# Three more du*B products on GpSimd, and a du product for the first unit, in a one-core Mamba and mixture-of-experts layer

## The chip, the cores and the metric

One core of one Trainium2 chip runs the whole layer. The metric is the device time of one execution in microseconds (us). Engine names in the rows are those of the profiler: PE is TensorE's matmul, PEld its weight load, DVE is VectorE, ACT is ScalarE, POOL is GpSimd, SP is SyncE, which here only issues transfers.

## The reference

The input is x of shape (4, 32, 32, 64): four sequences of 1,024 tokens with 64 channels. A Mamba block (128 inner channels, 16 states) is added to x, and a routed expert layer (8 experts, one for each token) is added to the result. The part that matters here is the selective scan of one sequence:

```
dA = exp(d_t[..., None] * A)                      # 16 states n, A is one column for each
h  = dA * h + (d_t * u_t)[..., None] * B_t        # recurrence along the 1,024 tokens
y  = einsum('bdn,bn->bd', h, C_t)                 # sum over the 16 states
```

With the 128 inner channels on the partitions, each state n of a sequence is a row operation on 128 x 1024: a decay Exp(A[n]*delta), a product du*B[n] with du = delta*u, a scan, a product h*C[n], and a sum over n.

## The kernel before

The work is cut into units: v = 0, 1, 2 are the first three sequences, v = 3 (CARRY) is the first 768 tokens of the fourth, v = 4 (LAST) its last 256 tokens. In each unit the loop runs over 16 states n, and a state of a unit is written (v, n) below. All engines run the same loop, each in its own written order, and meet by semaphores. For a state:

- ScalarE computes the decay with an Exp into one of three buffers of `dA` (`decay`, L709).
- VectorE multiplies du, which lies in PSUM as `Cp`, by the row B[n], which a transfer has spread over all partitions in `bsb`, into PSUM `Bp` (`drive`, L1289), and then scans into one of three buffers of `h` (`scan`, L1330).
- GpSimd multiplies h by the row C[n] in `csb` into `prod` (L532), and TensorE adds `prod` to the sum `Yp` with an identity matmul (L996).
- SyncE brings the rows B and C through four buffers each, `bsb` and `csb`: a row of state n+4 is asked for when the drive or the product of state n has freed its buffer, in one fixed order of issue.

For the states in the list POOLED, (v, 2) and (v, 5) of units 1 to 3, it goes another way. GpSimd makes du*B in place in `bsb` (its own `drive`, L583, from a copy of du in `te`), two states ahead of its product h*C. VectorE's drive of that state is left out. The decay of that state goes to PSUM `Bp`, which is free because no drive is in it, in two half rows (`decay_pooled`, L719): the first half may start when the first half of the scan of state n-1 has been read, the second when all of that scan is done. For that the scans of state n-1 and of state n are each cut in two halves (SPLIT). On ScalarE, `decay_pooled` of state n stands in iteration n-1, behind the whole-row decay of state n+1 and ahead of `back` and `front` of that iteration:

```
if n + 2 < 16 and (v, n + 2) not in POOLED:
    decay(v, n + 2)
if (v, n + 1) in POOLED:
    decay_pooled(v, n + 1)
```

Between the states, each engine does small steps of two other stages: `front(v + 1, n)` prepares the next sequence (norm, convolution, delta, du), and `back(v - 1, n)` finishes the sequence before (gate, projections, norms, routing). On ScalarE `front` has the four copies to `xnT` in iteration 0 (L646, L648), one half of the convolution's output in iteration 3 (L654), and in iteration 4 the block of Silu functions with a table load ahead of it and one behind it (L658 to L660, L639), called the Silu block below. `back` has the squares in iteration 2, the inverse root and the norm `n2` in iteration 3 (L736 to L755), and the copy `bT` (L760) in iteration 4. That copy needs a transposition by TensorE (L1028), which itself waits for `n2` and, in TensorE's order, for the copy of L654. On VectorE `front` has one masked copy (`copy_predicated`, L1282) in iteration 11.

Ahead of unit 0 VectorE computes du into `Cp` (L1458). There is no copy of du in `te` then, which is written for unit v+1 in iteration 13 of unit v (L549). GpSimd scales the rest of the normalised input there (`rest`, L523), which TensorE transposes for `xnT` of sequence 1.

Of the kernel before, what the change touches and what calls it, by code (L numbers as in the profile page):

```python
# [5 lines left out]
ALU = mybir.AluOpType  # L6
# [30 lines left out]
UNITS = [(b, 0, T) for b in range(B - 1)] + [(B - 1, 0, T - LT), (B - 1, T - LT, LT)]  # L37
V = len(UNITS)
LAST, CARRY = V - 1, V - 2
# [3 lines left out]
SENDS = {2: {1: [(0, 0)], 2: [(0, 1)], 4: [(0, 2)], 6: [(0, 3)]},  # L43
         3: {0: [(0, 4)], 1: [(0, 5)], 2: [(0, 6)], 4: [(0, 7)], **{5 + t: [(1, t)] for t in range(T)}}}
CSLOTS = 4
POOLED = [(v, n) for v in range(1, LAST) for n in (2, 5)]
SPLIT = [(v, n + i) for v, n in POOLED for i in (-1, 0)]


# [17 lines left out]
def metaformer_layer(nc, x, ln_g, ln_b, in_proj_w, conv_w, conv_b, x_proj_w, dt_proj_w, dt_proj_b, A_log,  # L67
# [7 lines left out]
    with ExitStack() as ctx:  # L75
        def sb(name, shape, dt=F32):
            return ctx.enter_context(nc.sbuf_tensor(name, shape, dt))
# [63 lines left out]
        u = sb("u", [P, 2, L])  # L141
        sz = sb("sz", [P, 2, L])
        delta = sb("delta", [P, 2, L])
# [10 lines left out]
        te = sb("te", [P, L])  # L154
# [81 lines left out]
             "f_dt f_am f_abs f_exp f_one f_ln f_sq f_less f_high f_pick f_delta f_dus f_du").split())  # L236

        s_mul, s_dA, s_scan, s_pP, s_sum, s_hl = map(sem, "s_mul s_dA s_scan s_pP s_sum s_hl".split())
        p_bx, p_dA, p_half = map(sem, "p_bx p_dA p_half".split())

        (b_yg, b_op, b_sq, b_y2, b_rs, b_n2, b_tr, b_n2T, b_pr, b_t1, b_tr3, b_h3T, b_lg, b_cg, b_rs3,
         b_lgt, b_h3, b_ld, b_ex, b_oh, b_base, b_acc, b_pos, b_prb, b_ids, b_idx, b_dve, b_dve2, b_dve3, b_res,
# [12 lines left out]
        def at(buf, b):  # L255

            return buf[:, b % 2, :]
# [8 lines left out]
        def over(col, n):  # L266

            return col.unsqueeze(2).broadcast_to([P, col.shape[1], n])
# [49 lines left out]
        def span(v):  # L318

            return slice(UNITS[v][1] * P, (UNITS[v][1] + UNITS[v][2]) * P)  # L320
# [49 lines left out]
        def _(sp):  # L370
# [60 lines left out]
            for v in range(LAST):  # L431
# [3 lines left out]
                for n in range(N):  # L435
# [11 lines left out]
                    if v == CARRY and n == 7:  # L447
                        sp.wait_ge(p_bx, len(POOLED))
                    if v == CARRY and n == 4:
# [23 lines left out]
        def _(pool):  # L473
            po = nc.gpsimd
# [44 lines left out]
            pool.wait_ge(g_rel, 1)  # L519
            pool.wait_ge(f_exp, 2)  # L520
            po.tensor_tensor(trel[:, :], trel[:, :], ex[:, :], ALU.add).then_inc(f_high, 1)
            pool.wait_ge(n_root, 1)
            po.tensor_tensor(rest, rest, over(fs[:, 5, T:B * T], C), ALU.mult).then_inc(n_z, 1)  # L523

# [9 lines left out]
            def front(f, n):  # L534
                if n == 9:
                    pool.wait_ge(f_ln, f + 1)
                    po.tensor_tensor(tabs[:, :], yt_free[:, :], tabs[:, :], ALU.subtract).then_inc(f_less, 1)
                if n == 7:
                    pool.wait_ge(f_exp, f + 2)
                    po.tensor_tensor(trel[:, :], trel[:, :], ex[:, :], ALU.add).then_inc(f_high, 1)  # L540
                if n == 12:
                    pool.wait_ge(f_pick, f + 1)
                    pool.wait_ge(f_high, f + 1)
                    if f >= 2:
                        pool.wait_ge(s_dA, N * (f - 1))
                    po.tensor_tensor(at(delta, f), trel[:, :], tabs[:, :], ALU.subtract).then_inc(f_delta, 1)
                if n == 13:
                    pool.wait_ge(f_delta, f + 1)
                    po.tensor_tensor(te[:, :], at(delta, f), at(u, f), ALU.mult).then_inc(f_dus, 1)  # L549
# [27 lines left out]

            def drive(v, n):
                k, c = N * v + n, span(v)
                pool.wait_ge(f_dus, UNITS[v][0])  # L580
                pool.wait_ge(b_in[k % CSLOTS], 16 * (k // CSLOTS + 1))
                row = bsb[:, k % CSLOTS, c]
                po.tensor_tensor(row, te[:, c], row, ALU.mult).then_inc(p_bx, 1)  # L583

            last_slot = po.to_reg(E * CAP - 1)
            for v in range(LAST):
                for n in range(16):
                    for w, t in SENDS.get(v, {}).get(n, ()):
                        scatter(w, t, t + 1)
                    if v:  # L590
                        back(v - 1, n)
                    if v + 1 < B:
                        front(v + 1, n)
                    if (v, n + 2) in POOLED:
                        drive(v, n + 2)
                    scan(v, n)
# [38 lines left out]
        def _(act):  # L635
# [5 lines left out]
            def front(f, n):  # L641
# [45 lines left out]
                if n == 8:  # L687
                    ac.activation(yt_free[:, :], yt_free[:, :], ACT.Copy, bias=-1.0).then_inc(f_ln, 1)
                    act.wait_ge(p_bx, sum(x < f for x, _ in POOLED))
                    ac.activation(te[:, :], ex[:, :], ACT.Square, scale=0.5 ** 0.5)  # L690
# [14 lines left out]
            def decay(v, n):  # L705
                k, c = N * v + n, span(v)
                if k >= 3:
                    act.wait_ge(s_scan, k - 2)
                ac.activation(dA[:, k % 3, c], at(delta, UNITS[v][0])[:, c], ACT.Exp,  # L709
                              scale=aneg[:, n:n + 1]).then_inc(s_dA, 2 if (v, n - 1) in POOLED else 1)  # L710

# [135 lines left out]
            for v in range(LAST):  # L847
# [5 lines left out]
                for n in range(16):  # L853
                    if n + 2 < 16 and (v, n + 2) not in POOLED:
                        decay(v, n + 2)
# [717 lines left out]
```

## Time and profile before

| what | value |
|---|---|
| median of 3 runs | 380.88 us (379.95 to 381.01) |
| the profiled execution | 380.34 us |
| its span, first to last instruction | 378.6 us |
| VectorE busy | 308.0 us, 81% of the span |
| GpSimd busy | 279.5 us, 74% |
| TensorE busy | 294.3 us, 78% |
| ScalarE busy | 232.6 us, 61% |

The profiled execution lies 0.54 us below the median of the runs, and 1.74 us of its time lie outside the span. The busy shares are means over the whole span. Unit 0 runs from 31.7 to 92.0 us in the span, unit 1 from 92.0 to 154.9, and in these two VectorE is busy for 58.5 of 60.3 us and for 59.8 of 62.9 us.

### The profile page before, as it was taken

How to read it: one execution, taken by the hardware profiler on the slowest of the kernel's cores; microseconds unless marked ns; L12 is line 12 of the kernel's file. 1: busy time of each engine (PE TensorE's matmuls, PEld its weight loads, DVE VectorE, ACT ScalarE, POOL GpSimd, SP SyncE). 2: the span in 40 equal slices, each digit the busy share in tenths (PEclk: the TensorE clock that was granted, in tenths of full speed). 3: DMA queues.
4: the chain of work that ended last, by engine and by line, in shares of the span. 5: the costliest groups of instructions: out<-in, count | busy, mean ns of one | idle time of the engine just before them, and what ended most of it. 6: DMA issues, size and time to landing. Idle time of an engine off the chain costs nothing.

```text
span 378.6 us, 4354 instructions
## 1 busy us (share of the span) xinstructions
PE 294.3 (78%) x1257; PEld 175.1 (46%) x1257; DVE 308.0 (81%) x360; ACT 232.6 (61%) x519; POOL 279.5 (74%) x200
## 2 busy tenths in 40 slices
PE   7831888847989896997889696679987679999940
PEld 3311333212635352553436263346565457888930
DVE  5799999999998999999999989899997126765820
ACT  4455989514788984688898329747654235565320
POOL 3445669888885899889699989599987605477771
PEclk9985799999998999899999789898999769999985
DMA  4879999988996997959978676999940090000000
GB/s 97 154 217 329 323 322 318 299 264 259 208 306 236 410 363 286 267 163 336 364 208 331 206 224 173 349 267 364 186 90 13 19 279 7 4 24 15 19 13 0
DMA packets 48626, 78.68 MB, mean 208 GB/s; under 512 B 16210, under 2 KB 31373, under 8 KB 48602
## 3 DMA queue, kind: packets, MB, share of 16 engines
q1 hardware_dynamic: 46362, 76.54, 65.2%
q0 software_dynamic: 2240, 1.86, 1.6%
q8 instruction: 10, 0.16, 0.2%
q14 instruction: 14, 0.11, 0.1%
HBM read 72.30 MB, written 7.54 MB: 211 GB/s over the span
## 4 chain that ended last, share of the span: by engine, by line
DVE 51%; issue 14%; POOL 13%; PE 11%; DMA 4%; ACT 3%; DVEq 1%; POOLq 0%; SPq 0%; ACTq 0%
DVE h L1330 31%; DVE Bp L1289 14%; POOL out_dram L627 7%; PE Yp L996 4%; POOL prod L532 3%; POOL slots L574 2%; DMA bsb<-bc_rows 2%; PE Cp L1165 2%; PE Bp L1179 1%; POOL h L603 1%; DMA csb<-slots 1%; DMA xs_in<-in_x_dram 1%; DVE h L1445 1%; PE Yp L1220 1%; PE Bp L1154 1%
## 5 line engine op out<-in xcount | busy, mean ns | idle before, releaser
L532 POOL TENSOR_TENSOR prod<-h,csb 128x1024 f32<-128x1024 f32 (+1 forms) x64 | 143.8, 2256 | 19.7 <-DVE h L1330 8.7
L996 PE MATMUL Yp<-prod,ident 128*128 128x512 f32 (+1 forms) x256 | 123.2, 616 | 14.9 <-POOL prod L532 14.6
L1330 DVE TENSOR_TENSOR_SCAN h<-dA,Bp 128x1024 f32<-128x1024 f32 (+2 forms) x58 | 119.7, 2064 | 5.1 <-POOL prod L532 1.4
L996 PEld LDWEIGHTS Yp<-prod,ident 128*128 128x128 f32 x256 | 49.6, 206 | 75.2 <-issue 49.0
L709 ACT ACTIVATE dA<-delta,aneg 128x1024 f32<-128x1024 f32 (+1 forms) x58 | 62.9, 1092 | 19.8 <-DVE h L1330 15.6
L1289 DVE TENSOR_TENSOR Bp<-Cp,bsb 128x1024 f32<-128x1024 f32 (+1 forms) x58 | 67.7, 1168 | 3.4 <-DMA bsb<-bc_rows 1.2
L627 POOL DMA_INDIRECT out_dram<-dA,csb x30 | 30.1, 1002 | 27.6 <-DVE dA L1521 19.4
L574 POOL DMA_INDIRECT slots<-rows_,slot x30 | 30.2, 1008 | 9.8 <-issue 5.1
L1165 PE MATMUL Cp<-prod,w1s 128*128 128x384 f32 (+1 forms) x64 | 21.2, 454 | 0.0
L1507 DVE TENSOR_TENSOR dA<-Bp,b2s 128x320 f32<-128x320 f32 (+1 forms) x8 | 3.8, 475 | 18.9 <-PE Bp L1179 18.9
L1179 PEld LDWEIGHTS Bp<-w2s,prod 128*128 128x128 f32 x152 | 18.1, 192 | 2.0 <-issue 0.4
L1179 PE MATMUL Bp<-w2s,prod 128*128 128x64 f32 x152 | 18.0, 273 | 0.2 <-ACT prod L900 0.2
L907 ACT ACTIVATE bsb<-Yp,b1c 128x256 f32<-128x256 f32 x16 | 7.6, 474 | 13.8 <-PE Yp L1196 13.8
L583 POOL TENSOR_TENSOR bsb<-te,bsb 128x1024 f32<-128x1024 f32 (+1 forms) x6 | 13.1, 2180 | 1.7 <-DMA bsb<-bc_rows 1.7
L719 ACT ACTIVATE Bp<-delta,aneg 128x512 f32<-128x512 f32 (+1 forms) x12 | 7.9, 656 | 10.2 <-DVE h L1330 10.1
L1165 PEld LDWEIGHTS Cp<-prod,w1s 128*128 128x128 f32 x64 | 11.4, 199 | 3.6 <-issue 0.9
L890 ACT ACTIVATE prod<-Bp 64x384 f32<-64x384 f32 (+1 forms) x16 | 6.8, 427 | 9.5 <-PE Bp L1154 9.2
L627 POOL DMA_INDIRECT out_dram<-dA,bsb x10 | 9.8, 984 | 3.0 <-issue 3.0
L703 ACT ACTIVATE Cp<-te 128x1024 f32<-128x1024 f32 x3 | 3.1, 1028 | 14.0 <-DVE Bp L1289 14.0
L540 POOL TENSOR_TENSOR trel<-trel,ex 128x1024 f32<-128x1024 f32 x3 | 7.1, 2374 | 5.9 <-ACT ex L681 5.9
L975 PE MATMUL M<-u,wdt 128*128 128x512 f32 x12 | 7.5, 710 | 5.0 <-ACT u L659 3.8
L948 PE MATMUL M<-ident,fz 128*64 128x128 f32 x24 | 4.0, 321 | 9.5 <-issue 9.5
(289 smaller groups left out, 596.2 us busy)
## 6 DMA issues: line engine op xcount, KB each, us to landing
bsb<-bc_rows SPq DMA_DIRECT2D x48, 512.0 KB, 5.7
csb<-bc_rows SPq DMA_DIRECT2D x48, 512.0 KB, 6.0
bsb<-bc_rows SPq DMA_DIRECT2D x16, 384.0 KB, 5.5
csb<-bc_rows SPq DMA_DIRECT2D x16, 384.0 KB, 5.8
csb<-slots SPq DMA_DIRECT2D x6, 325.0 KB, 5.2
slots<-fill SPq DMA_DIRECT2D x1, 1300.0 KB, 8.9
slots<-fill SPq DMA_DIRECT2D x10, 130.0 KB, 5.9
bcs<-bc_rows SPq DMA_DIRECT2D x2, 512.0 KB, 11.8
```

Of the source, the lines that this page charges most:

```text
L532: po.tensor_tensor(prod[:, k % 4, c], h[:, k % 3, c], csb[:, k % CSLOTS, c], ALU.mult).then_inc(s_pP, 1)
L574: po.indirect_dma_start(slots_dram[:, :], bass.IndirectOffsetOnAxis(ap=slot[:, v % 2, t:t + 1], axis=0), rows(v)[:, t, :], None, bounds_ch ...
L583: po.tensor_tensor(row, te[:, c], row, ALU.mult).then_inc(p_bx, 1)
L627: po.indirect_dma_start(out_rows, bass.IndirectOffsetOnAxis(ap=xe[e][:, k, R_ID:R_ID + 1].bitcast(I32), axis=0), yo[:, e % 2, k, :], None, ...
L709: ac.activation(dA[:, k % 3, c], at(delta, UNITS[v][0])[:, c], ACT.Exp, scale=aneg[:, n:n + 1]).then_inc(s_dA, 2 if (v, n - 1) in POOLED e ...
L719: ac.activation(Bp[:, c], at(delta, UNITS[v][0])[:, c], ACT.Exp, scale=aneg[:, n:n + 1]).then_inc(p_dA, 1)
L907: ac.activation(hid[:, j % 2, :], Yp[:, j % 2 * HALF:j % 2 * HALF + LW], ACT.Relu, bias=b1c[:, j:j + 1]).then_inc(d_hid, 1)
L996: ins = te_.matmul(Yp[:, c], idn, prod[:, k % 4, c], start=False, stop=(n == 15), skip_group_check=True)
L1165: te_.matmul(Cp[:, k * HALF:k * HALF + (k1 - k0) * P], w1s[:, e, k * P:(k + 1) * P], xT[:, e % 2, k0 * P:k1 * P], start=True, stop=True).t ...
L1179: ins = te_.matmul(turned_down(i)[:, (k - k0) * C:(k - k0 + 1) * C], part[:, e % 2, k * P:(k + 1) * P], w2s[:, e, x, :], start=(x == 0), s ...
L1289: ve.tensor_tensor(Bp[:, span(v)], Cp[:, span(v)], bsb[:, k % CSLOTS, span(v)], ALU.mult).then_inc(s_mul, 2 if (v, n - 1) in POOLED else 1)
L1330: ins = ve.tensor_tensor_scan(h[:, k % 3, c], decays, drives, h[:, k % 3, c.start - 1:c.start] if i else 0.0, ALU.mult, ALU.add)
```

## The change

The list POOLED takes in (0, 2) and (0, 5) in unit 0, and in unit 1 it holds the states 2, 4 and 6 in place of 2 and 5. Since `te` holds no du in unit 0, GpSimd computes one for it between two of its steps ahead of the unit, and its drives of unit 0 wait for that product.

```diff
-POOLED = [(v, n) for v in range(1, LAST) for n in (2, 5)]
+POOLED = [(v, n) for v, states in enumerate(((2, 5), (2, 4, 6), (2, 5), (2, 5))) for n in states]
...
             po.tensor_tensor(trel[:, :], trel[:, :], ex[:, :], ALU.add).then_inc(f_high, 1)
+            pool.wait_ge(f_du, 1)
+            po.tensor_tensor(te[:, :], at(delta, 0), at(u, 0), ALU.mult).then_inc(p_du, 1)
             pool.wait_ge(n_root, 1)
             po.tensor_tensor(rest, rest, over(fs[:, 5, T:B * T], C), ALU.mult).then_inc(n_z, 1)
...
             def drive(v, n):
                 k, c = N * v + n, span(v)
-                pool.wait_ge(f_dus, UNITS[v][0])
+                if v == 0:
+                    pool.wait_ge(p_du, 1)
+                else:
+                    pool.wait_ge(f_dus, UNITS[v][0])
```

The diff adds lines, so that a line L709 of before is L714 after, L719 is L724, and L646 to L660 are L651 to L665. The list moves instructions on ScalarE in two places.

The first place is ScalarE's order at the start of unit 0, from the decay of (0, 2) on. Before (dA is a whole-row decay):

```order
L709 ACTIVATE dA<-delta,aneg 128x1024
L646 ACTIVATE xnT<-M,bcol,gcol 64x512
L648 ACTIVATE xnT<-M,bcol,gcol 64x512
L646 ACTIVATE xnT<-M,bcol,gcol 64x512
L648 ACTIVATE xnT<-M,bcol,gcol 64x512
L709 ACTIVATE dA<-delta,aneg 128x1024 x2
L672 ACTIVATE w1s<-ident 8x2048
L709 ACTIVATE dA<-delta,aneg 128x1024
L654 ACTIVATE u<-M,cb 128x512
L709 ACTIVATE dA<-delta,aneg 128x1024
L658 ACT_TABLE_LOAD
```

After, the same stretch (Bp is a pooled decay, in two halves):

```order
L651 ACTIVATE xnT<-M,bcol,gcol 64x512
L653 ACTIVATE xnT<-M,bcol,gcol 64x512
L651 ACTIVATE xnT<-M,bcol,gcol 64x512
L653 ACTIVATE xnT<-M,bcol,gcol 64x512
L714 ACTIVATE dA<-delta,aneg 128x1024
L724 ACTIVATE Bp<-delta,aneg 128x512 x2
L714 ACTIVATE dA<-delta,aneg 128x1024
L677 ACTIVATE w1s<-ident 8x2048
L659 ACTIVATE u<-M,cb 128x512
L714 ACTIVATE dA<-delta,aneg 128x1024
L724 ACTIVATE Bp<-delta,aneg 128x512 x2
L663 ACT_TABLE_LOAD
```

The decay of (0, 2) has gone from ahead of the four copies to `xnT` to behind them and behind the decay of (0, 3); that of (0, 5) stands right ahead of the Silu block.

The second place is ScalarE's order in unit 1, from the squares of iteration 2 on. Before:

```order
L748 ACTIVATE y<-M 128x512
L736 ACTIVATE bs<-bs,eps 128x8
L738 ACTIVATE bs<-bs 128x8
L755 ACTIVATE n<-y,bs 128x64 x8
L654 ACTIVATE u<-M,cb 128x512
L709 ACTIVATE dA<-delta,aneg 128x1024
L719 ACTIVATE Bp<-delta,aneg 128x512 x2
L760 ACTIVATE bT<-M 65x512
L658 ACT_TABLE_LOAD
```

After, to the end of the Silu block (the pooled decays are those of (1, 4) and of (1, 6)):

```order
L714 ACTIVATE dA<-delta,aneg 128x1024
L724 ACTIVATE Bp<-delta,aneg 128x512 x2
L741 ACTIVATE bs<-bs,eps 128x8
L743 ACTIVATE bs<-bs 128x8
L760 ACTIVATE n<-y,bs 128x64 x8
L659 ACTIVATE u<-M,cb 128x512
L765 ACTIVATE bT<-M 65x512
L663 ACT_TABLE_LOAD
...
L644 ACT_TABLE_LOAD
L714 ACTIVATE dA<-delta,aneg 128x1024
L724 ACTIVATE Bp<-delta,aneg 128x512 x2
```

The pooled decay of (1, 5) stood behind the norm and ahead of `bT` and the Silu block. That of (1, 4) now stands ahead of the inverse root and the norm, and that of (1, 6) behind the whole Silu block and behind the decay of (1, 7).

## Rows read from the trace of the kernel before

**Rows 1.** The page's chain that ended last, shares of the span by engine.
```profile
DVE 51%; issue 14%; POOL 13%; PE 11%; DMA 4%; ACT 3%; DVEq 1%; POOLq 0%; SPq 0%; ACTq 0%
```
**Rows 2.** Waits of VectorE, 31 to 160 us: total, times, longest in us.
```profile
DVE Bp L1289 <- DMA bsb<-bc_rows: 1.2, 1, 1.2
```
**Rows 3.** Timeline of VectorE, unit 0: start and duration in us, then the instruction.
```profile
28.86 1.23 DVE L1458 TENSOR_TENSOR Cp<-delta,u 128x1024 f32<-128x1024 f32 x1
...
35.25 1.23 DVE L1289 TENSOR_TENSOR Bp<-Cp,bsb 128x1024 f32<-128x1024 f32 x1
...
42.42 1.23 DVE L1289 TENSOR_TENSOR Bp<-Cp,bsb 128x1024 f32<-128x1024 f32 x1
...
46.06 1.23 DVE L1289 TENSOR_TENSOR Bp<-Cp,bsb 128x1024 f32<-128x1024 f32 x1
...
53.35 1.23 DVE L1289 TENSOR_TENSOR Bp<-Cp,bsb 128x1024 f32<-128x1024 f32 x1
```
**Rows 4.** Timeline of VectorE, unit 1, around its two pooled states.
```profile
103.04 1.23 DVE L1289 TENSOR_TENSOR Bp<-Cp,bsb 128x1024 f32<-128x1024 f32 x1
...
106.69 1.23 DVE L1289 TENSOR_TENSOR Bp<-Cp,bsb 128x1024 f32<-128x1024 f32 x1
...
110.46 1.20 DVE L1330 TENSOR_TENSOR_SCAN h<-Bp,bsb 128x512 f32<-128x512 f32 x1
...
113.14 1.23 DVE L1289 TENSOR_TENSOR Bp<-Cp,bsb 128x1024 f32<-128x1024 f32 x1
```
**Rows 5.** Timeline of GpSimd: the step `rest`, and a drive of unit 1.
```profile
32.47 2.76 POOL L523 TENSOR_TENSOR fz<-fz,fs 128x1536 f32<-128x1536 f32 x1 [8.68 <-ACT fs L845]
...
94.36 2.35 POOL L583 TENSOR_TENSOR bsb<-te,bsb 128x1024 f32<-128x1024 f32 x1
```
**Rows 6.** Timeline of ScalarE, start of unit 0.
```profile
32.30 1.13 ACT L709 ACTIVATE dA<-delta,aneg 128x1024 f32<-128x1024 f32 x1
36.41 0.78 ACT L646 ACTIVATE xnT<-M,bcol,gcol 64x512 f32<-64x512 f32 x1 [2.97 <-PE M L948]
...
39.58 2.19 ACT L709 ACTIVATE dA<-delta,aneg 128x1024 f32<-128x1024 f32 x2
```
**Rows 7.** Timeline of ScalarE, unit 1, iterations 3 to 5.
```profile
104.20 0.35 ACT L736 ACTIVATE bs<-bs,eps 128x8 f32<-128x8 f32 x1
...
106.84 0.67 ACT L654 ACTIVATE u<-M,cb 128x512 f32<-128x512 f32 x1
...
110.58 0.69 ACT L719 ACTIVATE Bp<-delta,aneg 128x512 f32<-128x512 f32 x1 [0.62 <-DVE h L1330]
111.21 0.58 ACT L760 ACTIVATE bT<-M 65x512 f32<-65x512 f32 x1
111.85 1.28 ACT L658 ACT_TABLE_LOAD   x1
...
116.61 1.15 ACT L709 ACTIVATE dA<-delta,aneg 128x1024 f32<-128x1024 f32 x1
```
**Rows 8.** Timeline of TensorE, unit 1: the transpositions ahead of `bT`.
```profile
108.77 0.60 PE L1028 MATMUL M<-ident,n 128*65 128x128 f32 x4
```
**Rows 9.** Timeline of VectorE, unit 1: the drives of (1, 7) and (1, 8).
```profile
116.78 1.23 DVE L1289 TENSOR_TENSOR Bp<-Cp,bsb 128x1024 f32<-128x1024 f32 x1
...
121.55 1.23 DVE L1289 TENSOR_TENSOR Bp<-Cp,bsb 128x1024 f32<-128x1024 f32 x1 [1.17 <-DMA bsb<-bc_rows]
```
**Rows 10.** Timeline of SyncE's queue: issues of B rows (1, 5) and (1, 6).
```profile
96.91 0.32 SPq L409 DMA_DIRECT2D bsb<-bc_rows  x1
...
104.30 0.32 SPq L409 DMA_DIRECT2D bsb<-bc_rows  x1
```
**Rows 11.** Timeline of GpSimd: its drive of (1, 5), which waited for that row.
```profile
107.17 2.37 POOL L583 TENSOR_TENSOR bsb<-te,bsb 128x1024 f32<-128x1024 f32 x1 [1.72 <-DMA bsb<-bc_rows]
```
**Rows 12.** Masked copies: one ahead of unit 0 (timeline), three in the units (by line, ns).
```profile
26.28 1.29 DVE L1452 COPY_PREDICATED tabs<-small,te 128x1024 f32<-128x1024 uint8 x1
...
L1282 DVE COPY_PREDICATED tabs<-small,te x3: 1482/2289/2469, 76.4 to 199.6; 128x1024 f32<-128x1024 uint8 x3
```

More of the change, by code:

```diff
@@ L238, in metaformer_layer @@
         s_mul, s_dA, s_scan, s_pP, s_sum, s_hl = map(sem, "s_mul s_dA s_scan s_pP s_sum s_hl".split())
-        p_bx, p_dA, p_half = map(sem, "p_bx p_dA p_half".split())
+        p_bx, p_dA, p_half, p_du = map(sem, "p_bx p_dA p_half p_du".split())
         (b_yg, b_op, b_sq, b_y2, b_rs, b_n2, b_tr, b_n2T, b_pr, b_t1, b_tr3, b_h3T, b_lg, b_cg, b_rs3,
```

## The prediction

> **What bounds the kernel now.** I read the page's chain first: VectorE carries half of it [rows 1]. The chain mixes stages, so I looked next at what VectorE waits for in the two units that the change touches. From 31 to 160 us there is one wait, of 1.2 us, for a B row [rows 2]. So in units 0 and 1 the time is VectorE's queue: what comes off it is gained, and what makes it wait is lost, one for one, as long as the rest keeps up. Then the timelines give the price of a state. An ordinary one takes (53.35 - 46.06) / 2 = 3.64 us [rows 3]. A split state and the pooled one behind it take together, from drive to drive, 113.14 - 106.69 = 6.45 us, against 7.29 us for two ordinary ones [rows 3, 4]. A product moved to GpSimd is thus worth 0.84 us, not the whole 1.23 us of the drive, if its two operands are there in time: du*B from GpSimd, and the decay in PSUM from ScalarE. VectorE asks for both 110.46 - 106.69 = 3.77 us after the drive of the state before, and the next drive starts 2.68 us after the pooled scan has started (113.14 - 110.46) [rows 4]. The question for each added product is who delivers by then.
>
> **The du product on GpSimd.** VectorE has du's inputs ready and its own du done at 28.86 + 1.23 = 30.1 us [rows 3]. No product of this du by GpSimd is in the trace; the nearest row is its drive of the same shape, 2.35 us, and the bound above is the 2.76 us of the longer `rest` [rows 5]. So it runs to about 32.5 us. `rest`, behind it in GpSimd's queue, started at 32.47 us after 8.68 us of idleness, since ScalarE's roots came only then [rows 5]. The new product fits into that gap and costs nothing; at 2.76 us it would push `rest` by 0.4 us.
>
> **GpSimd's products in unit 0.** `rest` ends at 35.2 us; the drive of (0, 2) follows, to 37.6 us. VectorE wants it at 35.25 + 3.77 = 39.0 us: in time, by 1.4 us. The product h*C of (0, 0) starts 2.3 us later than it did, but an ordinary state gives GpSimd 3.64 us for 2.35 us of work, so the backlog is worked off by two states. Nothing here costs.
>
> **The decay of (0, 2).** Before, ScalarE had it done at 32.30 + 1.13 = 33.4 us, ahead of the copies to `xnT` [rows 6]. Now it is behind them, as the order shows. The copies can't start before `rest` is transposed; they take ScalarE from 36.41 to 39.58 us, and the decay of (0, 3) comes next [rows 6]. The two decays there take 2.19 us with the second 1.15 us long, so the second starts 1.04 us after the first: the first half row starts at 40.6 us and takes 0.69 us [rows 6, 7]. With 0.1 us for the hand-over VectorE scans at 41.4 us, where 39.0 us was due: a wait of 2.4 us that no trace row of before has. The drive of (0, 3) comes at 41.4 + 2.68 = 44.08 us against 42.42 us [rows 3]: **+1.66 us**. Bounds: -0.84 us if the halves were ready, and +2.06 us with the 0.4 us from above.
>
> **The decay of (0, 5).** It stands ahead of the Silu block, as that of (1, 5) did. The price is that of a pair: **-0.84 us**. It sends the Silu block later, behind the pooled decay. What is late next is the decay of (0, 7). The drive of (0, 4) comes at 46.06 + 1.66 = 47.7 us, the second half Exp 3.77 us on, at 51.5 us, to 52.2 us; the block takes 116.61 - 111.85 = 4.76 us [rows 7], the decay 1.15 us: done at 58.1 us. Its scan is due at 47.7 + 6.45 + 3.64 + 1.3 = 59.1 us, the last term being a drive of 1.23 us and a hand-over. That leaves 1.0 us of cover; beyond it each us would be lost.
>
> **Unit 1, state 4 for state 5.** On the clock of before (all of unit 1 moves with VectorE), the drive of (1, 3) starts at 103.04 us [rows 4]. The pair (3, 4) costs the same 6.45 us as (4, 5) did: 0 against before. The drive of (1, 5) is then at 109.49 us.
>
> **Unit 1, the third product.** VectorE wants the decay of (1, 6) at 109.49 + 3.77 = 113.26 us. ScalarE's way there goes through five steps. The second half row of (1, 4) starts when the scan of (1, 3) is done, 110.58 - 106.69 = 3.89 us after its drive, at 106.93 us, and the next step starts 0.63 us on [rows 4, 7]: 107.56 us. The root, the norm and the convolution's copy took 104.20 to 106.84 + 0.67, or 3.31 us [rows 7]: 110.87 us. TensorE waits for that copy and transposes in 0.60 us [rows 8]: with two hand-overs of 0.06 us, `bT` starts at 111.6 us. From `bT` to the decay of (1, 7) it is 116.61 - 111.21 = 5.40 us, the Silu block among it [rows 7]: 117.0 us. The decay of (1, 7) holds ScalarE for 1.04 us and the first half of (1, 6) for 0.69 us: VectorE scans at 118.8 us, 5.5 us late. The drive of (1, 7) comes at 118.8 + 2.68 = 121.48 us and that of (1, 8) 3.64 us on, at 125.12 us. Before, that one came at 121.55 us, with its 1.17 us of waiting for a B row [rows 9], which the delay covers. **+3.57 us** (also 5.5 - 0.84 - 1.17, but for rounding). The bounds of this term are -0.84 us, if everything were in time and the row came as much earlier, and the whole +3.57 us.
>
> **GpSimd's drive of (1, 6)** needs the B row that was issued at 104.30 us. Its landing is not shown; the one issued at 96.91 us had GpSimd wait until 107.17 us, 10.26 us after issue [rows 10, 11]. As slow, it would land at 114.6 us, and the drive would be done at 117.0 us, still ahead of 118.8 us. It costs nothing because ScalarE is later.
>
> **The masked copy.** It takes 1.29 us when GpSimd is idle, and 1.48, 2.29 and 2.47 us in the units [rows 12], where GpSimd's products of 2.35 us run. That of unit 1 met GpSimd well. All of GpSimd's work now lies otherwise to it. I take the mean of the three, 2.08 us, for unit 1: **+0.6 us**. The ends are 1.29 us and 1.29 + 2.35 = 3.64 us for each, -2.4 to +4.7 us in all. The Trainium skill ("SBUF — State Buffer", Who interferes with whom) says that a VectorE instruction with two SBUF inputs and a GpSimd instruction that reads SBUF share one read port, and the second waits for all of the first. By that rule a copy caught right behind the start of a product takes the 3.64 us, and unit 1 alone would lose 2.2 us instead of 0.6; the rows so far show at most 2.47 us.
>
> **The sum.** 1.66 - 0.84 + 3.57 + 0.6 = +5.0 us. Behind unit 1 everything follows from VectorE, so nothing gives this back. On the profiled execution's 380.34 us that makes 385.3 us, 1.3% more; against the median of the runs, 0.54 us higher, it would be 385.8 us. I stay with 385.3 us.
>
> **The rivals.** *It gains, as three more products should.* If ScalarE had both decays ready (for (0, 2) it would have to get past the copies 2.4 us sooner, for (1, 6) 5.5 us sooner), unit 0 would gain 1.68 us; in unit 1 the drive of (1, 8) would only wait longer for its B row, so 378.7 us. For it: ScalarE is busy for 61% of the time only. Against it: idle time elsewhere does not move an instruction ahead in its queue. 0.07. *Only the row counts in unit 1.* If the Silu block came earlier, the slow B row of (1, 6) would hold its scan to 117.0 us: +1.8 us there, 382.9 us with the copies as before. 0.07. *The copies lose all that they can*, +4.7 us in place of +0.6: 389.4 us. GpSimd would have to start a product just ahead of each of the three; in the trace this happened fully to none. 0.09. *The stalls are short*, about 2 us instead of 5.5 us in unit 1, so that they and the gains cancel: about 380.5 us. For it: TensorE and ScalarE may reorder their waits against each other in a way that I did not follow. 0.05. The forecast itself has 0.72; its own range, with the copies from -2.4 to +2.7 us, is 382.3 to 387.4 us.
>
> **The numbers.** The range 382.0 to 388.0 us takes in the forecast, the second rival and part of the third. A measurement of this kernel can tell about 0.3% (1.1 us) from no change. Faster than that has the 0.07 of the first rival, within it the 0.05 of the fourth, slower 0.88.
>
> **What would show it.** In the profile after: VectorE idle for about 2.4 us ahead of the pooled scan of (0, 2) and 5.5 us ahead of that of (1, 6), both released by ScalarE's half-row Exp; no wait for B rows at the drive of (1, 8); the du product inside GpSimd's gap; the drive of (0, 3) 1.66 us later than before, and that of (0, 6) 0.8 us. A scan of (1, 6) released by GpSimd would speak for the row; unit 0 ending earlier than before would make the first step wrong, and the prediction with it.

## The result

The change makes the kernel slower: 388.5 us against 380.69 us (medians of 10 runs each), a ratio of 1.0204 with a 95% interval of 1.0165 to 1.0243. That is 7.8 us, with 6.3 to 9.3 us as the interval; whether it is more or less than 2%, the interval leaves open. The direction was forecast, the size was not: 385.3 us, with a range that ended at 388.0 us.

The profiled execution of the changed kernel took 390.18 us, with a span of 388.4 us; it is 1.7 us above the median of its runs. In the chain of the profile's page VectorE gives up 10 points, and ScalarE takes 10% where it had 3% [rows 1]:

```profile
DVE 41%; issue 17%; POOL 14%; PE 13%; ACT 10%; DMA 2%; DVEq 1%; ACTq 1%; POOLq 0%; SPq 0%
```

VectorE's waits from 31 to 165 us (total, times, longest in us) show where this comes from. The wait for a B row [rows 2] is gone, and two waits for ScalarE's half-row decays have come:

```profile
DVE h L1335 <- ACT Bp L724: 7.8, 2, 5.5
DVE Bp L1294 <- issue: 0.3, 1, 0.3
```

VectorE's timeline has both at their places, and the masked copies of units 0 and 1 (start and duration in us, then the instruction; in brackets the idle time before it and what ended it):

```profile
41.36 1.22 DVE L1335 TENSOR_TENSOR_SCAN h<-Bp,bsb 128x512 f32<-128x512 f32 x1 [2.37 <-ACT Bp L724]
...
44.06 1.23 DVE L1294 TENSOR_TENSOR Bp<-Cp,bsb 128x1024 f32<-128x1024 f32 x1
...
54.16 1.23 DVE L1294 TENSOR_TENSOR Bp<-Cp,bsb 128x1024 f32<-128x1024 f32 x1
...
77.16 3.37 DVE L1287 COPY_PREDICATED tabs<-small,te 128x1024 f32<-128x1024 uint8 x1
...
93.71 1.23 DVE L1294 TENSOR_TENSOR Bp<-Cp,bsb 128x1024 f32<-128x1024 f32 x1
...
120.51 1.22 DVE L1335 TENSOR_TENSOR_SCAN h<-Bp,bsb 128x512 f32<-128x512 f32 x1 [5.46 <-ACT Bp L724]
...
126.85 1.23 DVE L1294 TENSOR_TENSOR Bp<-Cp,bsb 128x1024 f32<-128x1024 f32 x1
...
142.97 3.23 DVE L1287 COPY_PREDICATED tabs<-small,te 128x1024 f32<-128x1024 uint8 x1
```

Read against before: the drive of (0, 3) has gone from 42.42 to 44.06 us, that of (0, 6) from 53.35 to 54.16 us [rows 3], the first of unit 1 from 92.01 to 93.71 us, that of (1, 8) from 121.55 to 126.85 us [rows 9]. The copies took 3.37 and 3.23 us, the third one 3.28 us, where they had taken 1.48 to 2.47 us [rows 12].

ScalarE's timeline shows why the scans waited. The two halves of (0, 2) come behind the copies to `xnT` and a decay (compare [rows 6]), and the halves of (1, 6) behind `bT`, the Silu block and a decay (compare [rows 7]):

```profile
39.53 1.15 ACT L714 ACTIVATE dA<-delta,aneg 128x1024 f32<-128x1024 f32 x1
40.59 1.28 ACT L724 ACTIVATE Bp<-delta,aneg 128x512 f32<-128x512 f32 x2
...
52.36 1.28 ACT L663 ACT_TABLE_LOAD   x1
...
113.24 0.59 ACT L765 ACTIVATE bT<-M 65x512 f32<-65x512 f32 x1 [0.74 <-PE M L1033]
...
118.65 1.15 ACT L714 ACTIVATE dA<-delta,aneg 128x1024 f32<-128x1024 f32 x1
119.70 1.28 ACT L724 ACTIVATE Bp<-delta,aneg 128x512 f32<-128x512 f32 x2
```

GpSimd's timeline has the du product in its gap, `rest` at its old time [rows 5], and the drive of (1, 6) at once, with no wait for its row:

```profile
30.12 2.35 POOL L523 TENSOR_TENSOR te<-delta,u 128x1024 f32<-128x1024 f32 x1 [6.39 <-DVE Cp L1463]
32.42 2.76 POOL L525 TENSOR_TENSOR fz<-fz,fs 128x1536 f32<-128x1536 f32 x1
...
63.11 2.37 POOL L542 TENSOR_TENSOR trel<-trel,ex 128x1024 f32<-128x1024 f32 x1 [2.84 <-ACT ex L686]
...
72.38 6.98 POOL L534 TENSOR_TENSOR prod<-h,csb 128x1024 f32<-128x1024 f32 x3
...
111.53 2.35 POOL L588 TENSOR_TENSOR bsb<-te,bsb 128x1024 f32<-128x1024 f32 x1
```

The line at 72.38 us explains the copy of 3.37 us. These are three products back to back: the third starts at about 77.0 us, 0.15 us before VectorE issues the copy, and ends at 79.36 us. The copy ends at 80.53 us, 1.17 us later. It waited for the rest of the product. The kernel before had shown the same in its copy of unit 0, which was issued 1.04 us behind the start of a product, and ended 1.15 us after its end at 77.67 us:

```profile
75.31 2.36 POOL L532 TENSOR_TENSOR prod<-h,csb 128x1024 f32<-128x1024 f32 x1 [0.91 <-issue]
...
76.35 2.47 DVE L1282 COPY_PREDICATED tabs<-small,te 128x1024 f32<-128x1024 uint8 x1
```

### The profile page after: what moved, and what is told of

The parts are those of the page before. It is cut to its first block, busy times and chain, and to the rows that moved or that the text cites. A ratio compares the mean times of both kernels' runs of the same rounds, so it can differ in the third digit from the quotient of the medians.

```text
span 388.4 us, 4370 instructions
## 1 busy us (share of the span) xinstructions
PE 305.1 (79%) x1257; PEld 181.2 (47%) x1257; DVE 309.1 (80%) x363; ACT 233.4 (60%) x522; POOL 287.3 (74%) x204
## 4 chain that ended last, share of the span: by engine, by line
DVE 41%; issue 17%; POOL 14%; PE 13%; ACT 10%; DMA 2%; DVEq 1%; ACTq 1%; POOLq 0%; SPq 0%
DVE h L1335 25%; DVE Bp L1294 9%; POOL out_dram L632 6%; POOL prod L534 4%; ACT dA L714 3%; POOL slots L576 3%; PE Yp L1001 2%; PE Cp L1170 2%; PE Yp L1225 2%; PE M L1041 1%; PE Bp L1184 1%; POOL h L608 1%; ACT Bp L724 1%; DMA csb<-slots 1%; DMA xs_in<-in_x_dram 1%
## 5 line engine op out<-in xcount | busy, mean ns | idle before, releaser
L1335 DVE TENSOR_TENSOR_SCAN h<-dA,Bp 128x1024 f32<-128x1024 f32 (+2 forms) x55 | 109.7, 1994 | 5.2 <-POOL prod L534 1.6
L714 ACT ACTIVATE dA<-delta,aneg 128x1024 f32<-128x1024 f32 (+1 forms) x55 | 59.7, 1092 | 20.0 <-DVE h L1335 15.9
L1294 DVE TENSOR_TENSOR Bp<-Cp,bsb 128x1024 f32<-128x1024 f32 (+1 forms) x55 | 64.0, 1164 | 2.7 <-issue 0.3
L588 POOL TENSOR_TENSOR bsb<-te,bsb 128x1024 f32<-128x1024 f32 (+1 forms) x9 | 20.1, 2238 | 0.0
L724 ACT ACTIVATE Bp<-delta,aneg 128x512 f32<-128x512 f32 (+1 forms) x18 | 11.8, 664 | 11.2 <-DVE h L1335 11.0
L1335 DVE TENSOR_TENSOR_SCAN h<-Bp,bsb 128x512 f32<-128x512 f32 x9 | 10.9, 1209 | 8.0 <-ACT Bp L724 7.8
L980 PE MATMUL M<-u,wdt 128*128 128x512 f32 x12 | 8.5, 801 | 7.3 <-ACT u L664 5.6
L1225 PE MATMUL Yp<-h,ident 128*128 128x256 f32 x32 | 10.9, 485 | 2.5 <-POOL h L608 2.5
```

The source lines that it names most:

```text
L724: ac.activation(Bp[:, c], at(delta, UNITS[v][0])[:, c], ACT.Exp, scale=aneg[:, n:n + 1]).then_inc(p_dA, 1)
L1225: ins = te_.matmul(Yp[:, c], idn, h[:, ring(p // 2), (p % 2 * 2 + i) * LW:(p % 2 * 2 + i + 1) * LW], start=False, stop=(p == 7 and i == 1) ...
L1294: ve.tensor_tensor(Bp[:, span(v)], Cp[:, span(v)], bsb[:, k % CSLOTS, span(v)], ALU.mult).then_inc(s_mul, 2 if (v, n - 1) in POOLED else 1)
L1335: ins = ve.tensor_tensor_scan(h[:, k % 3, c], decays, drives, h[:, k % 3, c.start - 1:c.start] if i else 0.0, ALU.mult, ALU.add)
```

## The experiments

Each kernel of the table was run beside the kernel before on the same chip, in five rounds; the four further traces at the end of this section are one execution each. Ratios are to the kernel before; its median was about 382 us on those chips.

| run | median us | ratio | 95% interval | copies of units 0, 1, 2 in its trace, us |
|---|---|---|---|---|
| unit 0's half | 383.15 | 1.0030 | 1.0009 to 1.0051 | 3.36, 2.65, 3.27 |
| unit 1's half | 384.76 | 1.0092 | 1.0062 to 1.0123 | 2.47, 2.48, 3.26 |
| du product alone | 382.16 | 0.9997 | 0.9967 to 1.0028 | 2.47, 3.28, 2.65 |
| changed, GpSimd waits for the copy | 385.48 | 1.0104 | 1.0072 to 1.0136 | 1.29, 1.29, 2.67 |
| before, GpSimd waits for the copy | 382.20 | 1.0017 | 0.9989 to 1.0046 | 1.28, 3.30, 2.56 |
| changed, no copies | 380.33 | 0.9979 | 0.9951 to 1.0006 | none |
| before, no copies | 374.64 | 0.9824 | 0.9794 to 0.9855 | none |
| changed, ScalarE's order | 384.97 | 1.0101 | 1.0071 to 1.0130 | 1.93, 3.28, 2.67 |
| before, copy first | 378.24 | 0.9909 | 0.9882 to 0.9936 | 1.29, 1.66, 2.06 |
| changed, copy first | 385.71 | 1.0119 | 1.0074 to 1.0164 | 2.43, 2.79, 2.22 |
| changed, order and copy first | 382.09 | 1.0014 | 0.9978 to 1.0049 | 3.31, 2.24, 1.66 |
| (0, 5) alone, copy first | 378.68 | 0.9912 | 0.9880 to 0.9944 | 2.33, 1.81, 1.30 |

### The change in halves, and the du product alone

```diff
-POOLED = ... enumerate(((2, 5), (2, 4, 6), (2, 5), (2, 5))) ...
+POOLED = ... enumerate(((2, 5), (2, 5), (2, 5), (2, 5))) ...     # unit 0's half
+POOLED = ... enumerate(((), (2, 4, 6), (2, 5), (2, 5))) ...      # unit 1's half
+POOLED = ... enumerate(((), (2, 5), (2, 5), (2, 5))) ...         # du product alone
```

> Only unit 0's half of the change: du product and pooled (0, 2) and (0, 5), unit 1 as before with (1, 2) and (1, 5). Theory (late decays, and masked copies that meet GpSimd's products): 2.4 us of waiting at the scan of (0, 2), two pairs worth -0.84 us each, so +0.8 us, and the copies on top, +0.9 us for unit 0's (3.4 us as in the changed kernel) and 0 to 2.8 us for the other two: 381.4 to 385 us against 380.7. Rival (each moved product costs the same, through GpSimd's load): two thirds of the loss of 7.8 us, about 386 us.

> Only unit 1's half: du product kept, no pooled state in unit 0, unit 1 with (2, 4, 6). Theory: 5.5 us of waiting at the scan of (1, 6), +3.6 us, and the copies of units 1 and 2 up to +2.8 us: 384 to 387 us; unit 0 as before to 0.1 us. Rival (each moved product costs the same): one third of the loss, about 383.3 us.

> Only the du product on GpSimd ahead of unit 0, pooled states as before. Theory: it fits into GpSimd's idle time and costs nothing, 0.999 to 1.001 of before, first drive of unit 0 and the copies to xnT at the same times to 0.1 us. Rival: it delays the scaled input and with it the front of sequence 1, 1.002 or more.

Each half brought its own wait and not the other's. VectorE's waits in unit 0's half, from 31 to 165 us:

```profile
DVE h L1335 <- ACT Bp L724: 2.4, 1, 2.4
```

and in unit 1's half:

```profile
DVE h L1335 <- ACT Bp L724: 5.5, 1, 5.5
DVE h L1335 <- DVE Bp L1294: 0.5, 1, 0.5
```

Unit 0's half cost 1.1 us (0.3 to 2.0), unit 1's half 3.5 us (2.4 to 4.7). Unit 0's two products cost less than unit 1's one, so the products are not alike: the waits that they brought are for ScalarE's decays. Together the halves cost 4.6 us, and the whole change 7.8 us (6.3 to 9.3). The whole costs more than its halves, and no run shows why. In the traces unit 0 takes 62.1 us in its half and in the whole, and unit 1 takes 67.5 us in its half and 67.9 to 68.6 us in three traces of the whole. The du product alone changed nothing. GpSimd's timeline in it:

```profile
30.17 2.36 POOL L523 TENSOR_TENSOR te<-delta,u 128x1024 f32<-128x1024 f32 x1 [6.38 <-DVE Cp L1463]
32.49 2.76 POOL L525 TENSOR_TENSOR fz<-fz,fs 128x1536 f32<-128x1536 f32 x1
```

### Taking the copies out

```diff
-                    ve.copy_predicated(tabs[:, :], small[:, :], te[:, :]).then_inc(f_pick, 1)
+                    ve.memset(scrap[:, :], 0.0).then_inc(f_pick, 1)
```

Both kernels leave out the small-step branch of the softplus for sequences 1 to 3, which the copy selects.

> The changed kernel without the masked copies of the three units: a tiny memset of an unused tile stands in their place, so the small-step branch of the softplus is left out for sequences 1 to 3. Theory (the loss is two waits of 4.4 us net and longer copies): all copies gone, the kernel loses the 9.9 us they took and is 2 us faster than before; against the next kernel (before without copies) it is 4.4 us slower. Rival (a third cost, clock or tail, of 2 us or more): 6 us or more slower than the next kernel.

> The kernel before without the masked copies (the same memset in their place, the same part left out). Theory: 6.2 us less than before, the sum of its three copies, if nothing else comes to wait; its distance to the kernel above is the pure cost of the two waits, 4.4 us. Rival: GpSimd or TensorE take part of the 6.2 us back, 3 us or less.

The distance between these two is the price of the waits without any copy in it: 0.9979 - 0.9824 of 382 us is 5.9 us (5.7 us by the medians). The theory had 4.4 us, the rival 6 us or more; with these intervals the distance hardly tells them apart. VectorE's waits in the changed kernel without copies:

```profile
DVE h L1336 <- ACT Bp L725: 7.8, 2, 5.5
DVE yt L1351 <- PE Yp L1002: 1.2, 1, 1.2
DVE Bp L1295 <- issue: 0.3, 1, 0.3
```

and in the one of before without copies:

```profile
DVE yt L1346 <- PE Yp L997: 0.4, 1, 0.4
```

The second has no wait for a B row, so the 1.17 us that I set against the delay are not there to be covered. The changed kernel's wait for TensorE's sum `Yp` at the end of unit 0 is 0.8 us longer than that of before (1.2 against 0.4 us), so not all of the 5.9 us are the waits for ScalarE. Taking its copies out made the kernel before 6.7 us faster (1.76% of 382), more than the 6.2 us that they take in its first trace and less than the 7.8 us of the mean of its three traces.

### Making GpSimd wait, or VectorE copy first

```diff
+                    if n == 11 and v + 1 < B:
+                        pool.wait_ge(f_pick, v + 2)      # GpSimd, ahead of its product of state 11
                     scan(v, n)
```

> The changed kernel, with GpSimd waiting for VectorE's masked copy before its product h*C of state 11, so that no product starts just ahead of the copy. Theory: the three copies fall from 3.2 to 3.4 us to 1.3 to 1.5 us, the two waits stay: 388.5 - 5.8 = about 382.7 us. Rival (the loss beyond the two waits is TensorE's clock and the tail): copies shorter but the time stays above 386 us.

> The kernel before with the same wait ahead of the product h*C of state 11. Theory: the copies of 2.47, 1.48 and 2.29 us fall to 1.3 us each, 2.3 us less: about 378.3 us. Rival: what the copy gains the delayed product takes back, at the scan of state 14 or at the end of the unit: 380.7 us or more.

In the changed kernel this took 3.8 us off (1.0104 against 1.0204), less than the 5.8 us expected. The copies of units 0 and 1 fell to 1.29 us (ns, least, median and most of the three):

```profile
L1289 DVE COPY_PREDICATED tabs<-small,te x3: 1290/1295/2671, 77.3 to 204.8; 128x1024 f32<-128x1024 uint8 x3
```

but the product held back came late to the sum at the end of unit 0, a wait of 1.7 us:

```profile
DVE h L1337 <- ACT Bp L726: 7.8, 2, 5.5
DVE yt L1352 <- PE Yp L1003: 1.7, 1, 1.7
```

In the kernel before it gained nothing: the time is the one that the rival named, but mostly by another way, since the copies of units 1 and 2 met the product of state 10 instead:

```profile
L1284 DVE COPY_PREDICATED tabs<-small,te x3: 1282/2558/3298, 76.4 to 199.9; 128x1024 f32<-128x1024 uint8 x3
```

The other way round works better. VectorE copies right behind the scan of state 11, ahead of the drive of state 12:

```diff
                 ins.then_inc(s_scan, 1)
+                if n == 11 and v + 1 < B:
+                    front(v + 1, n)
                 if n + 1 < 16 and (v, n + 1) not in POOLED:
                     drive(v, n + 1)
...
-                    if v + 1 < B:
+                    if v + 1 < B and n != 11:
                         front(v + 1, n)
```

> The kernel before with the masked copy right behind the scan of state 11, ahead of the drive of state 12, so that it is issued about when GpSimd's product 11 becomes ready and not 1.2 us behind its start. Theory: 1.3 us where GpSimd has no backlog (unit 0), up to 2.2 us where it has: 1 to 2.5 us faster than before. Rival: GpSimd's product wins the port and the copy takes 3.5 us each time: slower by 3 us.

> The changed kernel with the masked copy ahead of the drive of state 12. Theory (two waits plus copies that meet GpSimd's products): the copies fall from 9.9 us to about 5 us as in the kernel before with that order, the waits of 2.4 and 5.5 us stay; 3 to 5 us faster than the changed kernel, so 1.006 to 1.013 of before, and about 5.8 us above the kernel before with the same order, as between the two kernels without copies. Rival (the copies only shift a wait that shows elsewhere): 1.018 or more.

The kernel before became 0.9% faster, 3.5 us, more than the 1 to 2.5 us of the theory. Its copies took 5.0 us in all:

```profile
L1282 DVE COPY_PREDICATED tabs<-small,te x3: 1294/1655/2059, 75.5 to 196.8; 128x1024 f32<-128x1024 uint8 x3
```

In unit 0 the copy now starts ahead of GpSimd's product of state 11, and it is the product that waits: it takes 3.25 us instead of 2.36 us.

```profile
73.26 2.29 DVE L1330 TENSOR_TENSOR_SCAN h<-dA,Bp 128x1024 f32<-128x1024 f32 x1
75.46 1.29 DVE L1282 COPY_PREDICATED tabs<-small,te 128x1024 f32<-128x1024 uint8 x1
76.64 1.24 DVE L1289 TENSOR_TENSOR Bp<-Cp,bsb 128x1024 f32<-128x1024 f32 x1
...
75.68 3.25 POOL L532 TENSOR_TENSOR prod<-h,csb 128x1024 f32<-128x1024 f32 x1 [0.92 <-issue]
```

The same edit in the changed kernel gave 3.2 us, but its copies still took 7.4 us, where about 5 us were expected:

```profile
L1287 DVE COPY_PREDICATED tabs<-small,te x3: 2218/2434/2785, 75.9 to 205.1; 128x1024 f32<-128x1024 uint8 x3
```

The two differ by 2.1%, 8.0 us; the 5.9 us of the kernels without copies and 2.4 us of copies make 8.3 us.

### ScalarE's order

```diff
+AHEAD = [(0, 2), (0, 3), (0, 7), (1, 6), (1, 7)]
...
+                    for m in (3, 7):                     # ScalarE, between back and front
+                        if (v, m) in AHEAD and n == m - 3:
+                            decay(v, m)
+                            if (v, m - 1) in AHEAD:
+                                decay_pooled(v, m - 1)
                     if v + 1 < B:
                         front(v + 1, n)
```

> The changed kernel with another order on ScalarE alone: the decays of (0, 3) and (0, 2) ahead of the copies to xnT, those of (0, 7), (1, 7) and (1, 6) ahead of the Silu block. Theory: the waits of 2.4 and 5.4 us at the pooled scans are gone and the pairs gain their 0.84 us, 1.7 to 2.5 us in all; the masked copies are still 2.5 to 3.3 us long: 1 us faster to 1.5 us slower than before, and 6 us faster than the changed kernel. Rival (GpSimd's products are late themselves, ScalarE only hides it): a wait of 2 us or more at the pooled scans, released by GpSimd's product, stays.

> The changed kernel with both edits: ScalarE's decays ahead of the copies to xnT and of the Silu block, and the masked copy ahead of the drive of state 12. Theory: no wait above 1.3 us at a pooled scan, short copies; the three products gain up to 2.5 us less the 2.4 us of small waits that ScalarE's new order left: 0.984 to 0.992 of before. Rival: GpSimd's backlog makes the copies long whatever their place, 1.000 or more.

The big waits are gone with ScalarE's order alone, which shows that it made them; GpSimd's product released none. VectorE's waits, with the order:

```profile
DVE h L1341 <- ACT dA L715: 1.9, 2, 1.3
DVE h L1341 <- ACT Bp L725: 0.5, 1, 0.5
DVE yt L1356 <- PE Yp L1007: 0.4, 1, 0.4
```

and with the order and the copy first:

```profile
DVE h L1341 <- ACT dA L715: 3.2, 2, 2.6
DVE h L1341 <- ACT Bp L725: 0.5, 1, 0.5
```

What is left are decays behind the Silu block, now those of (1, 8) and (1, 9). The time did not follow as the theory had it. The order alone was 1.01% slower than before, 3.9 us, where the theory ended at 1.5 us, while its traced execution took 380.8 us; the trace does not show what the other executions lost. With the copy first the kernel is as fast as before, the time that the rival named, and 3.9 us slower than the kernel before with the copy first. So the three products pay nothing in this order, even with their decays put ahead: what they take from VectorE's drives comes back as late decays in unit 1 (66.0 us from its first drive to that of unit 2, against 62.0 us in the kernel before with the copy first) and, in unit 0, as a copy of 3.3 us.

### The one product whose decay was in time

> Of the change only the du product and the pooled (0, 5), whose decay stands ahead of the Silu block, with the masked copy ahead of the drive of state 12. Theory: no wait at the pooled scan, one pair's 0.84 us on top of what the copy's place gives (0.991 of before): 0.987 to 0.990. Rival: the later Silu block makes GpSimd late and the copy of unit 0 long, 0.992 to 0.996.

Only (0, 5), with the du product and the copy first, ran at 0.9912: no gain over 0.9909 without it. Its pair did save its 0.84 us, but the copy of unit 0 took 2.33 us instead of 1.29 us:

```profile
L1287 DVE COPY_PREDICATED tabs<-small,te x3: 1302/1809/2329, 74.5 to 197.7; 128x1024 f32<-128x1024 uint8 x3
```

This was the rival's mechanism, with a result between the two expectations.

### More traces of the same two kernels

> The kernel before once more, for its trace. Theory (the 1.48 us copy of unit 1 and the 1.17 us wait for a B row were chances of the one execution that the prediction read): the copies sum to about 8.4 us as with the du product alone (2.5, 3.3, 2.6), and no wait for a B row at the drive of (1, 8). Rival (they belong to the kernel): 1.5 us and 1.2 us again.

> The changed kernel once more, for its trace. Theory: waits of 2.4 and 5.5 us at the two pooled scans to 0.1 us, copies of 3.2 to 3.4 us in units 0 and 1, and a tail from the first drive of unit 4 of about 109.5 us instead of 111.6 us. Rival: the waits vary too, and the long tail is the change's.

> A third trace of the kernel before, same expectations as the second: copies of about 2.5, 3.3 and 2.6 us, no wait for a B row at the drive of (1, 8); rival 1.5 us in unit 1 and 1.2 us of waiting.

> A third trace of the changed kernel, same expectations as the second: 2.4 and 5.5 us of waiting, copies of 3.2 to 3.4 us in units 0 and 1.

The copies of the two further traces of before (ns):

```profile
L1282 DVE COPY_PREDICATED tabs<-small,te x3: 2478/3285/3292, 76.5 to 201.2; 128x1024 f32<-128x1024 uint8 x3
```

in the second, and in the third

```profile
L1282 DVE COPY_PREDICATED tabs<-small,te x3: 2465/2686/3055, 76.3 to 199.6; 128x1024 f32<-128x1024 uint8 x3
```

and those of the changed kernel, in its second trace

```profile
L1287 DVE COPY_PREDICATED tabs<-small,te x3: 2607/3123/3373, 77.2 to 207.5; 128x1024 f32<-128x1024 uint8 x3
```

and in its third:

```profile
L1287 DVE COPY_PREDICATED tabs<-small,te x3: 2486/3281/3379, 77.4 to 206.8; 128x1024 f32<-128x1024 uint8 x3
```

So before's copies take 9.1 and 8.2 us, not 6.2 us, and the changed kernel's 9.1 and 9.1 us, not 9.9 us. Its copy of unit 1 took 2.61 and 2.49 us, where 3.2 to 3.4 us was expected. VectorE's drive of (1, 8) in the second trace of before starts without a wait, where the first had 1.17 us:

```profile
120.53 1.23 DVE L1289 TENSOR_TENSOR Bp<-Cp,bsb 128x1024 f32<-128x1024 f32 x1
```

The waits of the changed kernel were 2.38 and 5.53 us, and 2.38 and 5.46 us. Its spans were 387.7 and 385.9 us, those of before 380.7 and 379.7 us: 6.6 us apart on the mean. The long tail of the first trace did not come again: from the first drive of unit 4 to the end it took 111.56 us there, 109.3 and 109.1 us in the two further traces of the changed kernel, and 109.17, 110.2 and 109.5 us in the three of before. The rows of that stretch, with the granted clock behind the engines, are for the first trace of the changed kernel

```profile
276.84:388.40 111.56, 87.18 (x528) 71.12 (x528) 58.49 (x147) 46.26 (x135) 66.05 (x66) 0.85 0.18 49
```

and for the first of before

```profile
269.43:378.60 109.17, 83.07 (x528) 67.73 (x528) 58.36 (x147) 46.32 (x135) 66.09 (x66) 0.90 0.22 49
```

For the same 528 matmuls TensorE was busy for 87.2 us at 0.85 and for 83.1 us at 0.90, both means between its two levels of 1.2 and 2.4 GHz. In the other four traces the clock of this stretch was 0.87 (the 110.2 us of before) to 0.90, so the longer tails went with the lower clock in both kernels. What lowered the clock, no run shows.

## Why the prediction was wrong

| step | predicted us | measured us |
|---|---|---|
| du product on GpSimd | 0 | 0: alone 0.9997 |
| wait for the decay of (0, 2) | 2.4 | 2.37 to 2.38 |
| (0, 2) net, (0, 5) net | +1.66, -0.84 | +1.64, -0.83 |
| wait for the decay of (1, 6) | 5.5 | 5.46 to 5.53 |
| credit for the B row's wait | -1.17 | -1.17 in one of three traces of before, 0 in two |
| masked copies | +0.6 | +3.6 against the first trace, +1.5 between the means of three |

**The mechanism of the waits was right.** Both waits came at their places and to 0.1 us, released by the half-row decays, and each half of the change brought its own. The chain of durations through ScalarE's queue, added up from rows, held through five steps. The first rival (all products gain) fell on this. The second (the B row of (1, 6) holds the scan) fell too: GpSimd's drive did not wait at all. So did the fourth, as the stalls were not short.

**The step that failed is the sizing of two terms of the sum from one execution, the masked copies and the credit for the B row.** The prediction said of the masked copy "I take the mean of the three, 2.08 us, for unit 1", and set the B row's wait of 1.17 us against the delay. In three traces of before, unit 1's copy took 1.48, 3.29 and 2.69 us, and the row's wait came once. Both belonged to that execution. Without the credit, the waits and pairs come to 2.38 + 5.46 - 3 x 0.84 = 5.3 us instead of 4.4 us; the two kernels without copies differ by 5.9 us.

**One share of the copies is the change's.** Unit 0's copy took 2.46 to 2.48 us in all traces without pooled states in unit 0 (before three times, unit 1's half, the du product alone), and 3.36 to 3.38 us in the four that had (0, 2) and (0, 5) and no further edit (the changed kernel three times, unit 0's half). The prediction gave it nothing of its own. The cause runs through the Silu block. The pooled decay of (0, 5) sends the block from 48.30 to 52.36 us. The prediction followed it to the decay of (0, 7), which is in time, and left out who else waits behind it: GpSimd's step of iteration 7, which waits 2.84 us for ScalarE and starts at 63.11 instead of 59.41 us. GpSimd works without a gap from there to the copy, and its product of state 11 starts just ahead of the copy. That (0, 5) alone made the copy of unit 0 longer by 1.0 us, with the copy in its better place, speaks for this. No run moved the Silu block alone, so the way through it is read from the traces and not shown by an experiment.

On the means of three traces, the waits and pairs (5.3 us), the copies (+1.5 us, of which unit 0 has 0.9) and the one wait for a B row (a third of 1.17 us) make 5.3 + 1.5 - 0.4 = 6.4 us. The spans of the same six traces differ by 7.7 us on the mean, close to the 7.8 us of the medians. By VectorE's first drive of each unit they differ by 1.8 us in unit 0, 4.9 us in unit 1, 0.7 us in unit 2 and 0.3 us behind it. What makes up the 1.3 us between 6.4 and 7.7 us stays open; the spans of one kernel spread by 2.1 us (before) and 2.5 us (changed).

**The rule on the port bore the third rival out in part.** A copy took between 1.28 and 3.38 us by where it met GpSimd's products, and the one of 3.37 us was 2.20 us of waiting for the rest of a product and 1.17 us of its own. That agrees with the Trainium skill ("SBUF — State Buffer", Who interferes with whom), by which the second of two instructions at the shared port waits for all of the first. I had the ceiling of 3.64 us for a copy, and let a mean of three rows outweigh it, although before's copy of unit 0 already ended just behind the product that it met. For the three together the ceiling makes 10.9 us and my values 6.8 us; 9.1 to 9.9 us were measured.

## What to carry to other kernels

Moving work from a full engine pays only if every operand of what is left arrives on time; follow each supplier's queue in its written order, step by step, and do it for everything behind the step that is moved, not only for the next one. Where a duration in a trace depends on how two engines happen to meet, read it in several traces, or take it at its bounds; a single wait in one trace is no credit to set a loss against. A short instruction that was seen to wait for a long one of another engine can be put right behind the event that releases both. In the kernel before this was worth 0.9% (378.24 us), the fastest kernel here that keeps the copies; in the changed kernel, where GpSimd was late, the copies still took 7.4 us.

## What the runs showed that I had not expected

- The masked copy reaches from 1.28 to 3.38 us for the same operands, and unit 1's varied by 1.8 us between three traces of the same kernel, while its scans and drives agreed to 0.01 us.
- Holding GpSimd back for VectorE's copy made two copies 2 us shorter each than in the first trace, and gave 1.7 us of it back at the end of unit 0, as TensorE's sum waited for the held product.
- The kernel with ScalarE's new order took 380.8 us in its traced execution and 384.6 to 385.3 us in five others. Its granted clock was 0.904 there and 0.882 to 0.892 in the five; its trace does not show where they lost the time.
